# A cross-attention and quantised-FFN kernel: per-column rows spread from four partitions, residual added on chip, new orders

### What does this kernel compute?

```python
def layernorm(x): return (x - mean(x)) / sqrt(var(x) + 1e-5)
def quant(x, inv_smooth):                  # row by row
    xs = x * inv_smooth                    # one factor a column
    scale = max(max(abs(xs)) / 127, 1e-8)
    return clip(round(xs / scale), -127, 127), scale

# x, ctx: (32, 128, 1024); w_gate, w_up: (512, 1024); w_down: (1024, 512)
q = layernorm(x)
x = x + softmax(q @ ctx.T) @ ctx           # y in the kernel
h = layernorm(x).astype(bfloat16)
qg, sg = quant(h, inv_gate)
qu, su = quant(h, inv_up)
gate = (qg @ w_gate.T) * sg * s_wgate      # s_w...: one factor a column
up   = (qu @ w_up.T)   * su * s_wup
inter = clip(silu(gate) * up, -10, 10).astype(bfloat16)
qi, si = quant(inter, inv_inter)
return x + (qi @ w_down.T) * si * s_wdown
```

### What was edited?

The six row loads become two: `smooth_rows` and `other_rows` each go into partitions 0, 32, 64 and 96 only, of tiles that a memset clears first, and a DVE shuffle in place copies each quadrant's first partition to its other 31 (`stream_shuffle` with a mask of zeros), one for each of the six rows. `ADDED_BY_DMA` is empty: all four tiles add the residual on chip (`add_residual`) and store the result once. `LOADS` and all four orders of steps are new.

```diff
--- before.py
+++ after.py
@@ -21,6 +21,7 @@
 LIMIT = 10.0
 WARM_UP = 12
 LAID_OUT = 4
+QUADRANT = 32
 
 
 
@@ -31,48 +32,49 @@
 
 
 LOADS = """
-x0_half:0 x0_half:1 ctx_t:0 ctx:0 x:1 ctx_t:1 ctx:1 inv_gate:0 inv_up:0 x:2 ctx_t:2 ctx:2 x:3 ctx_t:3 ctx:3
-w_gate:0 w_gate:1 w_up:0 w_up:1 s_gate:0 s_up:0 inv_inter:0 s_down:0 w_down:0 w_down:1
+x0_half:0 x0_half:1 x:1 ctx_t:0 smooth_rows:0 other_rows:0 x:2 ctx:0 ctx_t:1 ctx_t:2 x:3 ctx:1 ctx:2 w_gate:0
+ctx_t:3 w_gate:1 ctx:3 w_up:0 w_up:1 w_down:0 w_down:1
 """
 LAST_HALVES = (0, 1)
-ADDED_BY_DMA = (0, 1, 2)
+ADDED_BY_DMA = ()
 DVE_ORDER = """
-x_stats0:0 x_stats1:0 x_mean:0 x_centred:0 x_t_kept1:0 x_t_kept0:0 x_stats0:1 x_stats1:1 x_mean:1 row_max:0
-exp_bias:0 exp_inv:0 x_t_kept0:1 y_made0:0 row_max:1 x_stats1:2 x_stats0:2 y_made1:0 x_mean:2 exp_inv:1
-x_centred:2 y_made0:1 y_made1:1 x_stats0:3 y_mean:1 x_stats1:3 smoothed_gate:0 x_mean:3 most_gate:0 row_max:2
-scale_gate:0 smoothed_up:0 inverse_gate:0 exp_inv:2 most_up:0 x_t_kept0:3 scale_up:0 y_made1:2 inverse_up:0
-y_made0:2 most_gate:1 y_mean:2 checked:1 row_max:3 inverse_gate:1 y_var:2 most_up:1 exp_inv:3 y_normed:2
-smoothed_up:2 inverse_up:1 most_up:2 y_made0:3 scale_up:2 y_made1:3 inverse_up:2 gate_made:0 most_gate:2
-up_made:0 scale_gate:2 inverse_gate:2 y_normed:3 smoothed_gate:3 gate_made:1 most_gate:3 smoothed_up:3
-inverse_gate:3 most_up:3 most_inter:0 inverse_up:3 scale_inter:0 up_made:1 inverse_inter:0 inter_made:1
-gate_made:2 up_made:2 smoothed_inter:1 q_kept_inter:0 most_inter:1 checks_summed:0 scale_inter:1 inverse_inter:1
-rounded_inter:1 gate_made:3 up_made:3 most_inter:2 down_scaled0:0 scale_inter:2 inter_clipped:3 inverse_inter:2
-down_scaled1:0 down_scaled0:1 most_inter:3 judged:0 scale_inter:3 inverse_inter:3 down_scaled1:1 down_scaled0:2
-down_scaled1:2 down_scaled0:3 res_added0:3 down_scaled1:3 res_added1:3
+x_stats0:0 x_stats1:0 x_mean:0 x_stats1:1 x_stats0:1 x_mean:1 spread_inv_gate:0 row_max:0 exp_bias:0 x_stats1:2
+spread_inv_up:0 exp_inv:0 x_stats0:2 x_mean:2 y_made0:0 y_made1:0 y_mean:0 spread_s_down:0 row_max:1 exp_bias:1
+y_var:0 spread_s_gate:0 x_stats0:3 x_t_kept0:2 exp_inv:1 x_stats1:3 x_mean:3 y_made0:1 most_up:0 row_max:2
+exp_bias:2 scale_up:0 inverse_up:0 y_made1:1 y_mean:1 most_gate:0 spread_inv_inter:0 exp_inv:2 inverse_gate:0
+y_made0:2 y_made1:2 y_mean:2 spread_s_up:0 row_max:3 exp_bias:3 y_var:2 smoothed_up:1 most_gate:1 scale_gate:1
+inverse_gate:1 exp_inv:3 most_up:1 y_made1:3 scale_up:1 y_made0:3 y_mean:3 inverse_up:1 most_gate:2 gate_made:0
+scale_gate:2 inverse_gate:2 most_up:2 up_made:0 inverse_up:2 inter_made:0 inter_clipped:0 gate_made:1
+most_gate:3 scale_gate:3 inverse_gate:3 most_inter:0 up_made:1 most_up:3 inverse_inter:0 gate_made:2
+inverse_up:3 rounded_up:3 up_made:2 inter_made:2 inter_clipped:2 most_inter:1 scale_inter:1 inverse_inter:1
+gate_made:3 most_inter:2 scale_inter:2 inverse_inter:2 up_made:3 inter_made:3 inter_clipped:3 down_scaled0:0
+down_scaled1:0 most_inter:3 down_scaled0:1 inverse_inter:3 down_scaled1:1 down_scaled0:2 res_added1:1
+down_scaled1:2 down_scaled0:3 res_added1:2 down_scaled1:3 res_added1:3 checked:3 checks_summed:0 judged:0
 """
 ACT_ORDER = """
-x_centred:1 exp_made:0 probs_t_kept:0 x_t_kept1:1 exp_made:1 probs_t_kept:1 y_squared:0 x_t_kept1:2 x_t_kept0:2
-y_squared:1 x_centred:3 exp_made:2 x_t_kept1:3 probs_t_kept:2 checked:0 rounded_up:0 q_kept_gate:0 y_squared:2
-exp_made:3 silu_loaded:0 checked:2 probs_t_kept:3 q_kept_up:0 q_kept_gate:1 checked:3 y_squared:3 q_kept_up:1
-silu_made:0 q_kept_up:2 q_kept_gate:2 silu_made:1 checked:4 rounded_gate:3 checked:5 q_kept_gate:3 q_kept_up:3
-silu_made:2 silu_made:3 q_kept_inter:1 rounded_inter:2 q_kept_inter:2 rounded_inter:3 q_kept_inter:3
+x_centred:0 x_t_kept0:0 x_t_kept1:0 x_centred:1 exp_made:0 probs_t_kept:0 x_t_kept0:1 x_t_kept1:1 x_centred:2
+y_squared:0 exp_made:1 probs_t_kept:1 x_t_kept1:2 x_centred:3 exp_made:2 x_t_kept0:3 probs_t_kept:2 y_squared:1
+x_t_kept1:3 rounded_gate:0 y_squared:2 exp_made:3 probs_t_kept:3 q_kept_gate:0 q_kept_up:0 rounded_gate:1
+silu_loaded:0 y_squared:3 q_kept_gate:1 silu_made:0 rounded_gate:2 q_kept_up:1 rounded_up:2 q_kept_gate:2
+silu_made:1 rounded_gate:3 q_kept_up:2 q_kept_gate:3 silu_made:2 q_kept_inter:0 q_kept_up:3 checked:0
+silu_made:3 rounded_inter:2 q_kept_inter:1 checked:1 q_kept_inter:2 rounded_inter:3 q_kept_inter:3 checked:2
+checked:4 checked:5
 """
 POOL_ORDER = """
-x_rstd:0 x_rstd:1 exp_bias:1 y_mean:0 x_rstd:2 y_var:0 y_rstd:0 y_normed:0 y_var:1 y_rstd:1 x_rstd:3 exp_bias:2
-y_normed:1 rounded_gate:0 smoothed_gate:1 smoothed_up:1 scale_gate:1 exp_bias:3 y_rstd:2 rounded_gate:1
-scale_up:1 smoothed_gate:2 rounded_up:1 y_mean:3 rounded_up:2 y_var:3 y_rstd:3 rounded_gate:2 inter_made:0
-inter_clipped:0 scale_gate:3 smoothed_inter:0 scale_up:3 rounded_up:3 rounded_inter:0 inter_clipped:1
-inter_made:2 inter_clipped:2 smoothed_inter:2 inter_made:3 smoothed_inter:3 accumulated:0 accumulated:1
-accumulated:2
+x_rstd:0 x_rstd:1 x_rstd:2 y_rstd:0 y_normed:0 smoothed_up:0 smoothed_gate:0 x_rstd:3 rounded_up:0 scale_gate:0
+y_var:1 y_rstd:1 y_normed:1 smoothed_gate:1 y_rstd:2 y_normed:2 smoothed_gate:2 smoothed_up:2 rounded_up:1
+y_var:3 y_rstd:3 y_normed:3 scale_up:2 smoothed_gate:3 smoothed_inter:0 smoothed_up:3 scale_inter:0 inter_made:1
+scale_up:3 rounded_inter:0 inter_clipped:1 smoothed_inter:1 smoothed_inter:2 rounded_inter:1 smoothed_inter:3
+res_added0:0 scale_inter:3 res_added1:0 res_added0:1 res_added0:2 res_added0:3
 """
 PE_ORDER = """
-x_turned1:0 x_turned0:0 scored:0 x_turned0:1 probs_turned:0 x_turned1:1 attended0:0 scored:1 attended1:0
-probs_turned:1 attended0:1 attended1:1 x_turned1:2 x_turned0:2 scored:2 x_turned0:3 x_turned1:3 probs_turned:2
-attended1:2 attended0:2 q_turned_gate:0 scored:3 projected_gate:0 probs_turned:3 q_turned_up:0 q_turned_gate:1
-attended0:3 attended1:3 projected_up:0 q_turned_up:1 projected_gate:1 q_turned_up:2 q_turned_gate:2
-projected_up:1 projected_gate:2 projected_up:2 q_turned_gate:3 q_turned_up:3 q_turned_inter:0 projected_gate:3
-projected_up:3 lowered0:0 q_turned_inter:1 lowered1:0 lowered0:1 flag_summed:0 q_turned_inter:2 lowered1:1
-lowered0:2 q_turned_inter:3 lowered1:2 lowered0:3 lowered1:3
+x_turned0:0 x_turned1:0 scored:0 x_turned1:1 x_turned0:1 probs_turned:0 attended0:0 attended1:0 scored:1
+x_turned0:2 x_turned1:2 probs_turned:1 attended0:1 scored:2 attended1:1 x_turned0:3 probs_turned:2 x_turned1:3
+attended0:2 attended1:2 scored:3 q_turned_up:0 q_turned_gate:0 probs_turned:3 attended0:3 attended1:3
+projected_gate:0 q_turned_gate:1 projected_up:0 q_turned_up:1 projected_gate:1 q_turned_gate:2 projected_up:1
+q_turned_up:2 projected_gate:2 q_turned_gate:3 projected_up:2 q_turned_inter:0 q_turned_up:3 projected_gate:3
+projected_up:3 lowered0:0 q_turned_inter:1 lowered1:0 q_turned_inter:2 lowered0:1 lowered1:1 lowered0:2
+q_turned_inter:3 lowered1:2 lowered0:3 lowered1:3 flag_summed:0
 """
 
 
...
@@ -231,6 +234,10 @@
             return slice(h * HALF, (h + 1) * HALF)
 
 
+        def row_of(name):
+            lo, hi = ROWS[name]
+            return (smooth_all if name in SMOOTH_ROWS else other_all)[:, lo:hi]
+
         def centre_x(eng, n):
 
             t = n % TILES
@@ -269,7 +276,7 @@
         def smooth_y(eng, n, which):
             t = n % TILES
             if first_here("smoothed_" + NAMES[which], n):
-                eng.wait_ge(row_in["inv_" + NAMES[which]], 16)
+                eng.wait_ge(*made("spread_inv_" + NAMES[which], 0))
             eng.wait_ge(*made("y_normed", n))
             eng.tensor_tensor(smooth[which][:, t, :], yb[:, t, :], inv[which],
                               ALU.mult).then_inc(signal("smoothed_" + NAMES[which], n), 1)
...
@@ -369,10 +376,14 @@
                     sp.dma_start(cs[:, t, :], ctx[t]).then_inc(c_in[t], 16)
                 if kind == "ctx_t":
                     sp.dma_start(cts[:, t, :, :], ctx_t[t]).then_inc(ct_in[t], 16)
-                if kind in ROWS:
-                    lo, hi = ROWS[kind]
-                    to, of = (smooth_all, smooth_rows) if kind in SMOOTH_ROWS else (other_all, other_rows)
-                    sp.dma_start(to[:, lo:hi], of[:, lo:hi].partition_broadcast(P)).then_inc(row_in[kind], 16)
+                if kind == "smooth_rows":
+                    sp.wait_ge(rows_cleared["smooth"], 1)
+                    sp.dma_start(smooth_all[0:P:QUADRANT, :],
+                                 smooth_rows.partition_broadcast(P // QUADRANT)).then_inc(rows_in["smooth"], 16)
+                if kind == "other_rows":
+                    sp.wait_ge(rows_cleared["other"], 1)
+                    sp.dma_start(other_all[0:P:QUADRANT, :],
+                                 other_rows.partition_broadcast(P // QUADRANT)).then_inc(rows_in["other"], 16)
                 for which, weights in enumerate(("w_gate", "w_up", "w_down")):
                     if kind == weights:
```

(20 more changed lines are left out.)

### What does the profiler show before the change?

The page is one execution under the profiler, slowest core; times in us unless marked ns, Lnnn a source line. Parts: engine busy times, 40 slices in busy tenths (PEclk is TensorE's granted clock), DMA queues, the critical chain, the costliest instruction groups (busy, mean ns, idle before and its releaser), DMA issues.

```text
span 86.3 us, 1059 instructions; the slowest of 8 cores (82.5 to 86.3 us)
## 1 busy us (share of the span) xinstructions
PE 58.8 (68%) x318; PEld 34.9 (40%) x318; DVE 56.3 (65%) x117; ACT 40.3 (47%) x59; POOL 44.4 (51%) x58
## 2 busy tenths in 40 slices
PE   5974806996938025999944999599679999960000
PEld 5963805591428022449432345444344423410000
DVE  1096183216931996559997389999999999685000
ACT  6000027203180555956899949599991355300000
POOL 3015012000574189995899637999678787430000
PEclk9999999569999995559996599999999999999555
DMA  0969998999799999989999999310000000999993
GB/s 3 290 180 296 332 340 279 319 304 292 245 325 361 357 342 334 338 219 228 329 249 338 363 395 380 150 80 11 4 0 0 0 0 0 55 213 213 140 266 105
DMA packets 4760, 18.71 MB, mean 217 GB/s; under 512 B 528, under 2 KB 528, under 8 KB 3984
## 3 DMA queue, kind: packets, MB, share of 16 engines
q1 hardware_dynamic: 4320, 17.04, 61.0%
q0 software_dynamic: 432, 1.57, 11.8%
HBM read 14.94 MB, written 3.67 MB: 216 GB/s over the span
## 4 chain that ended last, share of the span: by engine, by line
DMA 23%; PE 15%; DVE 15%; POOL 13%; ACT 9%; issue 8%; SPq 7%; DVEq 0%; POOLq 0%
DMA xs<-x 23%; PE wide_ps L753 8%; PE wide_ps L810 4%; POOL inter_b L300 4%; DVE most L598 4%; ACT yb L494 3%; DVE inter L629 2%; ACT junk_act L527 2%; SPq L371 2%; POOL contexts L292 2%; DVE xs L638 2%; SPq L375 2%; DVE gate L620 2%; SPq L369 2%; ACT L512 1%
## 5 line engine op out<-in xcount | busy, mean ns | idle before, releaser
L753 PE MATMUL wide_ps<-contexts,probs_t 128*128 128x512 f32 x16 | 11.9, 874 | 2.8 <-ACT probs_t L488 2.7
L740 PE MATMUL score_ps<-contexts,xnt 128*128 128x128 f32 x64 | 9.1, 303 | 2.3 <-ACT xnt L475 1.3
L559 DVE BATCH_NORM_STATS2 x_st<-xs 128x6 f32<-128x512 f32 x8 | 5.2, 687 | 8.4 <-DMA xs<-x 8.4
L740 PEld LDWEIGHTS score_ps<-contexts,xnt 128*128 128x128 f32 x64 | 8.8, 218 | 3.7 <-issue 3.7
L728 PE MATMUL turn_ps<-ident,ys 128*128 128x128 f32 x32 | 4.7, 288 | 7.7 <-ACT ys L469 6.7
L590 DVE SCALAR_TENSOR_TENSOR ys<-wide_ps,exp_inv,xs 128x512 f32<-128x512 f32 x8 | 5.9, 747 | 5.9 <-PE wide_ps L753 5.9
L598 DVE TENSOR_REDUCE most<-contexts 128x1 f32<-128x1024 f32 x8 | 9.7, 1209 | 0.0
L527 ACT ACTIVATE junk_act<-w_f 128x2048 bf16<-128x2048 uint16 x5 | 9.5, 1901 | 0.0
L810 PE MATMUL wide_ps<-w_f,qi_t 128*128 128x512 bf16 x32 | 8.2, 388 | 0.1
L795 PE MATMUL gate_ps<-w_f,q_gate_t 128*128 128x512 bf16 x32 | 7.9, 387 | 0.0
L292 POOL TENSOR_SCALAR contexts<-contexts,q_inv 128x1024 f32<-128x1024 f32 x6 | 7.2, 1197 | 0.9 <-DVE q_inv L605 0.7
(11 more groups left out here) (81 smaller groups left out, 110.7 us busy)
## 6 DMA issues: line engine op xcount, KB each, us to landing
contexts<-ctx_t SPq DMA_DIRECT2D x4, 512.0 KB, 12.3
contexts<-ctx SPq DMA_DIRECT2D x4, 512.0 KB, 15.8
w_f<-w_gate SPq DMA_DIRECT2D x2, 1024.0 KB, 25.5
w_f<-w_up SPq DMA_DIRECT2D x2, 1024.0 KB, 28.8
w_f<-w_down SPq DMA_DIRECT2D x2, 1024.0 KB, 27.0
xs<-x SPq DMA_DIRECT2D x3, 512.0 KB, 14.5
out<-ys SPq DMA_DIRECT2D x3, 512.0 KB, 21.4
out<-xs POOLq DMA_DIRECT2D x3, 512.0 KB, 7.5
```

The lines of the kernel that those rows point to most:

```text
L740: last = pe.matmul(scores, xnt[:, t, c, :], cts[:, t, c, :], start=(c == 0), stop=(c == DC - 1))
L753: pe.matmul(wide_ps[h][:], probs_t[:, t, :], cs[:, t, half(h)], start=True, stop=True).then_inc(signal(f"attended{h}", n), 1)
```

### How fast was the old version?

| | before |
|---|---|
| time, median of 3 runs (lowest, highest) | 89.09 us (88.52, 89.8) |
| span of the profiled execution, slowest core | 86.3 us (cores 82.5 to 86.3) |
| busy TensorE matmul, DVE, ACT, POOL | 58.8, 56.3, 40.3, 44.4 us |
| moved by DMA | 18.71 MB, mean 217 GB/s |
| read from HBM, written to it | 14.94 MB, 3.67 MB |
| load of a weight half (1024 KB), issue to landing | 25.5 to 28.8 us, median |
| last stores (256 KB each), issue to landing | 7.2 us, median |
| one of ACT's weight checks (`checked`, 128x2048) | 1901 ns |

### What was predicted before the run?

Loads were taken to bound the kernel until 27.75 us, DVE arithmetic its second half. That half starting 5 to 8 us sooner, with its length and the end unchanged, gave 89.1 less 7, 82.0 us, range 79.0 to 86.5.

### What happened to the run time?

Faster: a run takes 7.9% less time than it did.

The changed kernel took 81.41 us (median of 4 runs, 81.15 to 81.64) against 89.43 us for the kernel before on the same chip (88.52 to 89.8). The ratio is 0.9215, with a 95% interval of 0.9135 to 0.9296: 7.9% faster. The slowest core's span fell from 86.3 to 79.8 us.

The account below looks back on a forecast made before the run.

Parts of the forecast that it names:

- the second half: From 52 us to the last residual add at 78.8 us: bound by DVE arithmetic, starting 5 to 8 us sooner, length unchanged.
- the 20.09 us from issue to landing of tile 3 of x: Early wait for loads, until 27.75 us: with bytes removed and loads reordered, this tile lands at about 17 us.
- the last ctx tile: ctx of tile 3, needed by its attention: lands at about 28 us, 3 to 4 us earlier, behind w_gate.
- six shuffles: Added on DVE over 4,608 columns: some 6 us, if each 512 columns cost about 0.745 us.
- DVE's total: DVE's busy time over the whole kernel: stays near 56 us, with work starting to fill its early idle time.
- POOL's total: POOL's busy time with four more multiplies at 2.484 us and five residual adds: about 52 us, still under DVE.
- the end stays at 7.5 us: Behind the last residual add: 7.50 us for the last store, unchanged, with the weight checks hidden behind it.
- The rival: POOL's doubled smoothing multiplies enter tile 3's chain and shuffles delay tile 0, ending at 91 us; chance of slower 0.05.

### Why was the prediction right on the time, and where its steps failed?

The main cause: on the slowest core the work up to the last attention add became 9.9 us shorter (50.8 to 40.9 us), because the new step lists ask for the tiles in the order in which the new list of loads, freed of the row broadcasts, brings them. No one part does it. The small row loads alone in the old kernel gained nothing (ratio 1.0139), and the new list of loads alone made it 3.2% slower; the new loads and steps, with broadcast rows and adding stores, took 4.2% off; the full change 7.9%. The largest step of those measured is the step lists: added to the new list of loads, with nothing else changed, they took the ratio from 1.0323 to 0.9577 (on two chips, each against the kernel before on its own). With the rows broadcast again in the changed kernel the gain was 4.8%, with the old order of loads in it 3.6%. What the new step lists do on the old loads and the old rows was not run. The new step lists also move steps from one engine to another (two centrings and several copies from DVE to ACT, multiplies to POOL); how much of their gain is order and how much this sharing out was not separated.

- Forecast: 82.0 us, faster. Measured: 81.41 us. The time was right, in part by luck: two errors offset each other.
- Forecast: the second half starts 5 to 8 us sooner and is as long as before. It started 9.9 us sooner and was 3.5 us longer (28.0 to 31.5 us from the last attention add to the last residual add). In that stretch DVE's busy time rose from 26.40 to 28.51 us and POOL's from 20.21 to 25.12. On all their cores the three kernels with old step lists took 28.0 to 29.4 us there, the five with new ones 29.5 to 33.1 (the longest with 3.9 us of waiting for a broadcast row): the length goes with the lists. Which of their steps make it longer stays open. It isn't TensorE's clock: granted 0.81 of full speed there on the slowest core, it was granted full speed on core 5, which took 31.4 us for it.
- Forecast: the 20.09 us from issue to landing of tile 3 of x bounds the start, and removing bytes shortens it, as that tile then lands at about 17 us. It landed at 19.3, but the step failed in its reason. The chain showed when the transfer was issued and landed; DVE itself stood idle only 3.20 us for it, and had other work in the list before and behind it. With the rows' bytes alone gone from the kernel before, the tile landed 4.6 us sooner, that wait vanished, and DVE, now with the shuffles in its list, reached tile 3's statistics at 28.41 us instead of 27.77.
- Forecast: the last ctx tile lands 3 to 4 us sooner, some 28 us. It was issued at 11.64 us and took 21.6, so it landed at 33.2 us, 2.8 us later than before (9.0 and 21.4). That cost nothing: the multiplication that reads it began at 36.92 us, and no engine waited for a load after 20 us.
- Forecast: six shuffles about 6 us; measured 6.1 (nine times the 0.745 us that it was worked out from would have been 6.7). DVE's total near 56 us: it was 60.4. Two of the 4.4 us are one cast that took 2.22 us instead of 0.23, 1.8 the memset. POOL's total some 52 us: it was 48.2. Of the 3.8 us between them 2.4 are its seven smoothing multiplies, which took 2.147 us each and not 2.484.
- Forecast: the end stays at 7.5 us, set by the last store, the checks hidden behind it. The length was right, the reason wrong. Without the adding stores the last halves landed in 3.3 us instead of 7.2, and the weight checks, now behind the last residual add, set the end instead: their flag was written 2.3 us behind that add, and the execution lasted 5.1 us more. With four of the six checks left out and the flag judged ahead of the last adds, the kernel took 78.68 us, 2.7 us less, and the end on the eight cores 4.5 to 4.8 us instead of 6.8 to 7.7. What the flag alone is worth with all six checks in place was not run.
- The rival, POOL's smoothing multiplies in the chain of tile 3, was there in part: the chain shows POOL with two of them in a row, 4.26 us from 38.46 us on, ahead of tile 3's normalisation. Of the shuffles, feared to delay tile 0, one stands in the chain with 0.73 us. Neither turned the result.

### What carries over to other kernels?

Where every engine runs a fixed list of steps, a load that lands sooner can be worth nothing until the list asks for it sooner (here tile 3 of x landed 4.6 us sooner and no time was gained): change loads and lists together, and test each alone to see which it hangs on. In a chain of waits, read the idle time of the engine at the end of a transfer, not the transfer's own length, as what can be won. A wait that all engines share at the end (a flag, a branch) counts as work of the end: put it ahead of the last results, so that it passes under the last store (here the end shrank from 7.4 to 4.8 us, with four checks gone as well).

### What did the runs show that was not expected?

A cast of 128x128 on DVE, 0.228 us before, took 2.224 us when POOL's memset of 128x2560 ran beside it (start us, us, ...), and it ended with the memset. In the four kernels with that memset the cast took 2.22 to 2.23 us, in the four without it 0.23.

```profile
1.41 2.23 POOL L438 MEMSET other_all<- 128x2560 f32 x1
1.50 2.22 DVE L566 CAST ident_b<-ident 128x128 bf16<-128x128 f32 x1 [0.48 <-POOL ident L436]
```

The Trainium skill, page "GPSIMD Engine Reference", § 8 "Key points", has GpSimd share its SBUF interfaces with VectorE, with contention for some kinds of DVE instructions; the trace agrees for this cast, with a tenfold time. It cost little here: DVE began its first statistics at 3.78 us, in the kernel before at 4.4 us.

The last stores of 256 KB landed in 7.2 us in the kernel before and in 3.3 us in the changed kernel. It goes with the adding stores just ahead of them: the four kernels that have these took 6.6 to 7.3 us (medians on core 3), the four without 2.6 to 3.5.
